# A gated mixture-of-experts kernel: another order of work in four engine queues, and another slot order of the raw operands

**Profiler page.** The page is one execution under the profiler, slowest core; times in us unless marked ns, Lnnn a source line. Parts: engine busy times, 40 slices in busy tenths (PEclk is TensorE's granted clock), DMA queues, the critical chain, the costliest instruction groups (busy, mean ns, idle before and its releaser), DMA issues.

```text
span 1718.3 us, 18894 instructions
## 1 busy us (share of the span) xinstructions
PE 1659.2 (97%) x7288; PEld 1370.3 (80%) x7288; DVE 1051.7 (61%) x1447; ACT 767.2 (45%) x916; POOL 1013.3 (59%) x280
## 2 busy tenths in 40 slices
PE   7999999979999999899999998999999979999999
PEld 6888888867888788778878876888788868888887
DVE  5677647772666477546656782566377947757551
ACT  3422332245555656465556564555655423222220
POOL 5444444466888787968887977888788510101000
PEclk9999999989999999999999999999999989999999
DMA  6565655575657655565675547558756875333320
GB/s 237 188 254 200 249 194 198 194 264 184 216 189 275 241 184 190 189 221 184 247 286 181 191 143 269 184 186 271 265 200 200 200 202 141 97 94 98 95 70 2
DMA packets 112826, 329.61 MB, mean 192 GB/s; under 512 B 9185, under 2 KB 76897, under 8 KB 77153
## 3 DMA queue, kind: packets, MB, share of 16 engines
q1 hardware_dynamic: 112736, 328.40, 56.4%
HBM read 261.23 MB, written 67.14 MB: 191 GB/s over the span
## 4 chain that ended last, share of the span: by engine, by line
PE 67%; POOL 4%; ACT 3%; DMA 3%; DVE 2%; issue 2%; SPq 0%; ACTq 0%; DVEq 0%
PE bank_b L611 12%; PE bank_b L613 12%; PE bank_b L615 12%; PE bank_e L611 6%; PE bank_e L613 6%; PE bank_e L615 6%; PE bank_a L611 4%; PE bank_a L613 4%; PE bank_a L615 4%; POOL right_low L435 3%; ACT gated L476 1%; DVE gated L847 1%; POOL left_low L419 1%; DMA blocks<-gated 1%; ACT right_high L452 1%
## 5 line engine op out<-in xcount | busy, mean ns | idle before, releaser
L435 POOL TENSOR_TENSOR right_low<-raw,right_high 128x2048 fp32r<-128x2048 f32 (+1 forms) x261 | 982.3, 3788 | 526.0 <-ACT right_high L452 526.0
L611 PE MATMUL bank_b<-right_high,left_high 128*128 128x512 f32 x1280 | 504.2, 394 | 35.2 <-ACT term L496 13.3
L613 PE MATMUL bank_b<-right_low,left_high 128*128 128x512 f32 x1280 | 502.6, 393 | 0.0
L615 PE MATMUL bank_b<-right_high,left_low 128*128 128x512 f32 x1280 | 502.3, 392 | 0.0
L452 ACT ACTIVATE right_high<-raw 128x2048 fp32r<-128x2048 f32 (+1 forms) x261 | 403.1, 1566 | 148.1 <-DMA raw<-we 81.0
L611 PEld LDWEIGHTS bank_b<-right_high,left_high 128*128 128x128 f32 x1280 | 243.1, 190 | 89.9 <-issue 23.4
L615 PEld LDWEIGHTS bank_b<-right_high,left_low 128*128 128x128 f32 x1280 | 242.9, 190 | 51.6
L613 PEld LDWEIGHTS bank_b<-right_low,left_high 128*128 128x128 f32 x1280 | 243.4, 190 | 50.4
L611 PE MATMUL bank_e<-right_high,left_high 128*128 128x512 f32 x640 | 251.3, 393 | 0.0
L613 PE MATMUL bank_e<-right_low,left_high 128*128 128x512 f32 x640 | 250.6, 392 | 0.0
L615 PE MATMUL bank_e<-right_high,left_low 128*128 128x512 f32 x640 | 250.4, 391 | 0.0
(11 more groups left out here) (55 smaller groups left out, 1124.7 us busy)
## 6 DMA issues: line engine op xcount, KB each, us to landing
raw<-we SPq DMA_DIRECT2D x103, 1024.0 KB, 5.4
raw<-spare SPq DMA_DIRECT2D x96, 1024.0 KB, 4.8
blocks<-gated SPq DMA_DIRECT2D x32, 1024.0 KB, 9.7
x_raw<-blocks SPq DMA_DIRECT2D x256, 128.0 KB, 2.8
spare<-raw SPq DMA_DIRECT2D x24, 1024.0 KB, 9.1
spare<-x_raw SPq DMA_DIRECT2D x8, 1024.0 KB, 8.5
raw<-wt SPq DMA_DIRECT2D x32, 256.0 KB, 5.0
x_raw<-x SPq DMA_DIRECT2D x6, 1024.0 KB, 9.3
```

The lines of the kernel that those rows point to most:

```text
L435: nc.gpsimd.tensor_tensor(right_low[b][:, k, :], raw[b][:, k, :], right_high[b][:, k, :].bitcast(F32), ALU.subtract).then_inc(low_made, 1)
L611: nc.tensor.matmul(bank[:, :], lhs_high[:, k, :], right_high[b][:, k, :], start=opens and k == 0, stop=False, skip_group_check=not opens)
L613: nc.tensor.matmul(bank[:, :], lhs_high[:, k, :], right_low[b][:, k, :], start=False, stop=False, skip_group_check=not opens)
L615: last = nc.tensor.matmul(bank[:, :], lhs_low[:, k, :], right_high[b][:, k, :], start=False, stop=k == KQ - 1, skip_group_check=not opens)
```

**Old kernel.**

| what | before |
| --- | --- |
| time, median of 3 runs | 1719.75 us (1719.33 to 1723.16) |
| profiled execution | 1720.09 us, span 1718.3 us |
| mean granted TensorE clock | 0.985 |
| TensorE busy | 1659.2 us (97%) |
| VectorE busy | 1051.7 us (61%) |
| GpSimd busy | 1013.3 us (59%) |
| ScalarE busy | 767.2 us (45%) |

**Reference program.**

```python
def _L0_rec_ref(x, We, Wg, Wt1, Wt2):
    B, D, H, E, T, HT = (512, 1024, 1024, 8, 4, 512)
    expert_out = jax.nn.relu(jnp.einsum('bd,ehd->bhe', x, We))
    gate = jax.nn.softmax(jnp.einsum('bd,ted->bet', x, Wg), axis=1)
    gated = jnp.einsum('bhe,bet->bht', expert_out, gate)
    h1 = jax.nn.relu(jnp.einsum('bht,tkh->bkt', gated, Wt1))
    out = jnp.einsum('bkt,tk->bt', h1, Wt2)
    return out
```

**Modification.** The right operands from the first Strassen step on take their raw slots by `(m + 3) % 4` instead of `m % 4`. The queues of ScalarE, VectorE, GpSimd and SyncE run the same operations in another order at the edge of chunk 0 and 1, at the later chunk edges, at the openings and around the first towers; two left low parts of chunks 2 and 3 (S1, S2) go from GpSimd to VectorE, and TensorE makes the gate's logits one job later. No matmul is added or removed.

```diff
-LEFT_ORDER = ((A11, A21, A12, A22), (S1, S2, A11, S3, A12, A22, S4), tuple(range(7)), tuple(range(7)))
-LOW_BY_POOL = ((), (S1, S2, A22, S4), (S1, S2, S4, A22), (S1, S2, S4, A22))
-LOW_BY_DVE = ((A11, A21, A12, A22), (A11, S3, A12), (A11, A12, S3), (A11, A12, S3))
+LEFT_ORDER = ((A11, A21, A12, A22), (A11, S1, S2, S3, A12, A22, S4), tuple(range(7)), tuple(range(7)))
+LOW_BY_POOL = ((), (S1, S2, A22, S4), (S4, A22), (S4, A22))
+LOW_BY_DVE = ((A11, A21, A12, A22), (A11, S3, A12), (A11, A12, S1, S2, S3), (A11, A12, S1, S2, S3))
...
+        def slot(m):
+            return m % RING if m < FIRST else (m + OF_W22) % RING
...
 # SyncE, end of chunk 0
-                    load(FIRST + 3)
+                    load(FIRST)
...
-                        load(FIRST + o)
+                        load(FIRST + 1 + o)
...
 # SyncE, Strassen steps and towers
-                    load_after(operand(S, j) + 2 * RING)
+                    if operand(S, j) + 2 * RING < EXPERT_RIGHTS + RING:
+                        load_after(operand(S, j) + 2 * RING)
...
             for g in range(PRODUCTS, JOBS):
                 load_gt(g)
+                if PRODUCTS + 4 <= g < PRODUCTS + 8:
+                    load_after(EXPERT_RIGHTS + g - PRODUCTS)
...
 # GpSimd
-            turn_of = {operand(STEPS, T3): [(1, j) for j in LOW_BY_POOL[1]]}
+            turn_of = {operand(STEPS, W21): [(1, S1), (1, S2)], operand(STEPS, T1): [(1, A22)],
+                       operand(STEPS, T3): [(1, S4)]}
             for c in range(2, CHUNKS):
-                turn_of[operand(c * STEPS - 1, T4)] = [(c, S1)]
-                turn_of[operand(c * STEPS, W11)] = [(c, S2)]
                 turn_of[operand(c * STEPS, T1)] = [(c, S4), (c, A22)]
...
 # ScalarE, end of chunk 0
-                        right_highs(operand(S + 1, OF_W11))
-                        right_highs(operand(S + 1, OF_W21))
+                        right_highs(operand(S + 1, 0))
                         if edge:
-                            for j in (S1, S2, A11, S3):
+                            for j in (A11, S1, S2, S3):
                                 left_highs(1, j)
-                        right_highs(operand(S + 1, OF_W12))
+                        right_highs(operand(S + 1, 1))
+                        if not edge:
+                            right_highs(operand(S + 1, 2))
                     if edge and k == C22:
+                        right_highs(operand(S + 1, 2))
                         left_highs(1, A12)
...
 # ScalarE, a Strassen step (after): the whole middle
+                if S % STEPS:
+                    act.wait_ge(c11_added, step(S, 0))
+                    relu_or_open(S, C11, 0, bank_a[0])
+                    if opens(S, C11):
+                        right_highs(at + 1)
+                    act.wait_ge(c11_added, step(S, 1))
+                    relu_or_open(S, C11, 1, bank_a[1])
+                    if not opens(S, C11):
+                        right_highs(at + 1)
+                    next_left(S, 1)
+                    copy_p5(S, 0)
+                    copy_p5(S, 1)
+                    right_highs(at + 2)
+                    next_left(S, 2)
+                    copy_v(S, 0)
+                    copy_v(S, 1)
+                    right_highs(at + 3)
+                    next_left(S, 3)
+                else:
+                    right_highs(at + 1)
                     for h in range(2):
                         act.wait_ge(c11_added, step(S, h))
-                        relu_or_open(S, C11, h, bank_a[h])
...
+                        copy_p5(S, h)
+                    right_highs(at + 2)
+                    gate_exp(S // STEPS)
+                    copy_v(S, 0)
+                    copy_v(S, 1)
+                    right_highs(at + 3)
                     for h in range(2):
                         relu_or_open(S, C11, h, bank_a[h])
...
 # TensorE, step 0 of a chunk: logits after both jobs of the third product
-                    if s == 0 and h == 0:
-                        gate_logits(c, other[0])
+                if s == 0:
+                    gate_logits(c, other[0])
...
 # VectorE, end of chunk 0
                         x_sum(1, S3)
+                        left_lows(1, A11)
+                        left_lows(1, S3)
                     for h in range(2):
                         weigh(S, k, h, first_banks[k][h])
                     if edge and k == C12:
-                        left_lows(1, A11)
-                        left_lows(1, S3)
+                        left_lows(1, A12)
                 if edge:
-                    left_lows(1, A12)
                     x_sum(1, S4)
...
 # VectorE, last step of a later chunk
                     x_sum(c + 1, S4)
+                    left_lows(c + 1, S1)
...
+                if edge:
+                    left_lows(c + 1, S2)
                 add_c12(S, 0)
```

More of the change, by code:

```diff
@@ L171, in mmoe_kernel @@
         for m in range(RIGHTS):
-            loads[m % RING] += 16 if m < EXPERT_RIGHTS else P // B * 16
-            came[m] = loads[m % RING]
+            loads[slot(m)] += 16 if m < EXPERT_RIGHTS else P // B * 16
+            came[m] = loads[slot(m)]
             heads.append(heads[m] + pieces(m))
@@ L271, in load @@
             def load(m):
-                b = m % RING
+                b = slot(m)
                 if m >= EXPERT_RIGHTS:
@@ L434, in _ @@
                     pool.wait_ge(high_made, high(m, piece))
-                    nc.gpsimd.tensor_tensor(right_low[b][:, k, :], raw[b][:, k, :], right_high[b][:, k, :].bitcast(F32),
+                    nc.gpsimd.tensor_tensor(right_low[b][:, k, :], raw[slot(m)][:, k, :], right_high[b][:, k, :].bitcast(F32),
                                             ALU.subtract).then_inc(low_made, 1)
@@ L450, in right_highs @@
                     else:
-                        act.wait_ge(raw_in[b], came[m])
-                    nc.scalar.activation(right_high[b][:, k, :], raw[b][:, k, :], ACT.Copy).then_inc(high_made, 1)
+                        act.wait_ge(raw_in[slot(m)], came[m])
+                    nc.scalar.activation(right_high[b][:, k, :], raw[slot(m)][:, k, :], ACT.Copy).then_inc(high_made, 1)
             def left_highs(c, j):
@@ L561, in _ @@
                 next_left(S, 0)
-                if not opens(S, C11):
+                if S % STEPS:
[18 more added lines that the diff above has]
+                    right_highs(at + 1)
@@ L563, in _ @@
                     for h in range(2):
                         act.wait_ge(c11_added, step(S, h))
-                        relu_or_open(S, C11, h, bank_a[h])
-                right_highs(at + 1)
-                next_left(S, 1)
-                if S % STEPS == 0:
+                        copy_p5(S, h)
+                    right_highs(at + 2)
                     gate_exp(S // STEPS)
[L570 to L573, removed]
@@ L574, in _ @@
-                right_highs(at + 2)
-                if opens(S, C11):
+                    copy_v(S, 0)
+                    copy_v(S, 1)
+                    right_highs(at + 3)
                     for h in range(2):
                         relu_or_open(S, C11, h, bank_a[h])
[L578 to L585, removed]
@@ L586, in _ @@
-                right_highs(at + 4)
+                act.wait_ge(c22_added, step(S, 0))
+                relu_or_open(S, C22, 0, bank_a[0])
+                if opens(S, C22):
+                    right_highs(at + 4)
+                act.wait_ge(c22_added, step(S, 1))
+                relu_or_open(S, C22, 1, bank_a[1])
+                if not opens(S, C22):
+                    right_highs(at + 4)
                 next_left(S, 4)
```

**Estimate beforehand.** TensorE, busy 1659.2 of 1718.3 us, was taken to bound the kernel, leaving only waits and slow clock to win. 35 us from waits plus 8 us from the clock gave 43 us: 1677 us, 1660 to 1700 us 8 times in 10.

**Effect.** The edit saved 2.3% of the run time.

| what | before | after |
| --- | --- | --- |
| time, median | 1719.9 us | 1680.0 us (1679.8 to 1680.44, 4 runs) |
| ratio to before, 95% interval | 1 | 0.9765 (0.9748 to 0.9781) |
| span of the profiled execution | 1718.3 us | 1678.0 us |
| TensorE busy | 1659.2 us | 1643.8 us |
| TensorE idle (span less busy) | 59.1 us | 34.2 us |

The kernel became 39.9 us faster. The 40.3 us of span between the two traces fall into two parts. TensorE's idle time fell by 24.9 us, and its busy time fell by 15.4 us although it runs the same 7288 matmuls. The second part goes with the higher mean granted clock (0.995 against 0.985).

What follows compares the result with a forecast made beforehand.

Steps and rivals of the forecast that it cites:

- The openings: At six openings TensorE waits 13.3 us for ScalarE's copy behind eight `gated` writes; moving the writes takes off 12 us.
- The later edges: Chunks 2 and 3: fewer GpSimd low parts and later logits remove most of 9.0 and 4.7 us waits: 11 us.
- the way to a slower kernel: S1's and S2's lows on VectorE hold adds at edges, S4's low holds the gate product: 1726 us; slower 0.03.
- The towers: First towers: 8.3 us wait for a load issued late, SyncE behind Wt1 loads; these move away: 8 us.
- The edge of chunk 0 and 1: A11's low part comes first, so TensorE's 8.9 us wait goes; part returns at the gate product: net 4 us.
- return of 5 us at the gate product: First edge: the gate product still needs S4's low part, now made after T1 and T2; about 5 us of wait returns.
- The clock: Stalls bring a slow clock, mean 0.985, some 25 us of full speed; about a third, 8 us, should return.

**Why the total came out as forecast, and where its steps missed.**

The main cause of the 39.9 us is that TensorE stands less behind work that other engines had queued in an unlucky order: its idle time fell from 59.1 to 34.2 us. With fewer stalls the clock stayed up (0.985 to 0.995), and the same matmuls took 15.4 us less busy time. The largest price measured for one part is that of ScalarE's order in the openings, the steps that write `gated` for the first time in a half: with only its old order there put back into the changed kernel, the time is 1697.99 us, 18 us more. SyncE's order at the towers, put back alone, costs 9.9 us (1689.94 us), the edge of chunk 0 and 1 3.8 us (1683.8 us). With the low parts of S1 and S2 and the logits of the later edges put back, the time is 1684.82 us; with the high parts of S1 and S2 at their late place in ScalarE's queue besides, 1696.1 us. These prices partly hang on one another, so their sum need not be the whole.

The forecast was 1677 us, 43 us off, and the time was 1680.0 us. The total held by luck in part, because two misses had opposite signs: 35 us were forecast from idle time and 24.9 us came; 8 us were forecast from the clock and 15.4 us came.

- **The openings, forecast 12 us.** TensorE waited there for ScalarE's copy of the fourth product, which stood behind eight writes to `gated`. The step that failed is that the change moves the writes out of the way of that copy at all six. At the three openings of step 0 it did. At the three of step 4 it put the writes ahead of the copy, where they wait for the store of `gated` (3.01 and 2.72 us at one), and 6.7 us of the 13.3 us stayed. With step 4 in the order of step 0 the wait was gone and the kernel took 1670.57 us.
- **The later edges, forecast 11 us by two low parts fewer on GpSimd and later logits.** The waits named did go (4.7 us for right low parts, 9.0 us to 0.5 us for the logits), but the forecast left out what the edits cost. The low part of S1 took 5.62 us on VectorE beside GpSimd, the adds behind it came late, and the gate product, the matmuls from which a chunk's gate is made, got a new wait (5.1 us in three places). In part this is what the forecast had named as the way to a slower kernel. With both edits put back the logits waited 6.8 us again, the new wait was gone, the waits of TensorE summed to 31.6 us against 31.5 us, and the kernel took 1684.82 us, with an interval that overlaps the changed kernel's. The wait for right low parts did not return there. It returned, all 4.7 us, when ScalarE besides made S1's high part late again: GpSimd then stood 7.07 us for it in place of 1.73 us. So the earlier high part was enough to cure GpSimd's queue, and the forecast did not price that line of the diff at all. Whether taking the low parts off GpSimd would have been enough by itself was not measured.
- **The towers, forecast 8 us.** Right: the 8.3 us wait for a load that SyncE issued late went. With SyncE's order put back a stall of 8.7 us returned, a clock of 0.83 in the 20 us window around its end, and 9.9 us of time.
- **The edge of chunk 0 and 1, forecast 4 us net.** The net was right: 3.8 us between the medians with that edge put back, 4.0 us in the waits. Of the forecast return of 5 us at the gate product it was 7.8 us. GpSimd's low parts of T1 and T2, which the forecast named, ended 3.1 us into that wait, and S4's low part took 2.35 us. Between them GpSimd idled 2.25 us for VectorE's sum S4, which the forecast had not counted: it took 4.87 us beside GpSimd. Without that idling the return would have been about 5.5 us, an estimate from these figures.
- **The clock, forecast a third of what it had cost.** Busy time fell by 15.4 us, about twice the 8 us. The clock has the levels 1.2 and 2.4 GHz, and behind a stall at a step 4 opening a matmul of 512 columns starts every 0.43 us instead of every 0.23 us. The Trainium skill's page "TensorE: Matmul & The Clock Gate", section "Wait — 56ns, not 53.3ns?", gives 426.7 ns for 512 columns at the low level; the trace's 0.43 us agrees. In the kernel before, four of the six stalls of 2.2 us at the openings were followed by such slow matmuls and two were not, so a stall often cost more than its own length.

**What to carry to other kernels.**

Price a reordering by walking each in-order queue and asking, for every instruction that moved, what it will wait for in its new place: an early place is no gain if the instruction then stands for a store and holds what TensorE needs. Where one engine seems overloaded, look first whether its queue stands for another engine's late instruction: here moving that instruction was enough (1696.1 to 1684.82 us), and with it in place, taking work off the engine made no difference in the waits. Count a stall of TensorE with the slow clock that may follow it, and measure parts of a change together as well as alone, since one part can change what another costs.

**What the runs showed of the hardware that was not expected.**

VectorE's sum of two SBUF tiles of 128x1024 took 4.87 us beside GpSimd and 1.2 us (3.61 us for three) without it; its subtraction of the same size took 5.62 us and 1.21 us. The mean granted clock differs between executions of one kernel: with the later edges put back, four runs took 1680.93 to 1687.62 us at mean granted clocks of 0.994 to 0.990, the faster run at the higher clock, so differences of a few us between such kernels have to be read from waits, not from times.
